# A state-space scan on four engines: elementwise products on pairs of steps instead of single steps

**Profile.** The page is one execution under the profiler, slowest core; times in us unless marked ns, Lnnn a source line. Parts: engine busy times, 40 slices in busy tenths (PEclk is TensorE's granted clock), DMA queues, the critical chain, the costliest instruction groups (busy, mean ns, idle before and its releaser), DMA issues. The chain is left out here.

```text
span 11161.3 us, 125264 instructions
## 1 busy us (share of the span) xinstructions
PE 9223.0 (83%) x28836; PEld 3747.7 (34%) x28836; DVE 9380.1 (84%) x9102; ACT 6684.2 (60%) x10154; POOL 7987.1 (72%) x4118
## 2 busy tenths in 40 slices
PE   3788888888888888888888888888868999999997
PEld 1222222222222222222222222222225555555554
DVE  5999899998999889999999999998966777777775
ACT  3677667666677766767667776766743333333332
POOL 2888888888888888888888888888862333333332
PEclk9899999999999999999999999999989999999998
DMA  5343433434333343343434334343330011011010
GB/s 171 84 103 90 100 96 94 108 96 102 92 95 98 92 101 92 98 105 94 103 91 103 93 92 102 92 105 98 97 93 17 25 29 28 25 29 28 25 28 20
DMA packets 525406, 902.30 MB, mean 81 GB/s; under 512 B 65400, under 2 KB 203808, under 8 KB 522400
## 3 DMA queue, kind: packets, MB, share of 16 engines
q1 hardware_dynamic: 524576, 893.08, 31.6%
HBM read 545.76 MB, written 75.50 MB: 56 GB/s over the span
## 5 line engine op out<-in xcount | busy, mean ns | idle before, releaser
L956 POOL TENSOR_TENSOR hc<-h,cq 128x1024 f32<-128x1024 f32 x2048 | 4801.8, 2361 | 774.2 <-DVE h L814 620.3
L704 ACT ACTIVATE dA<-dt,A 128x512 f32<-128x512 f32 x4096 | 2782.1, 687 | 2327.1 <-DVE h L814 2286.2
L814 DVE TENSOR_TENSOR_SCAN h<-dA,state,dbx 128x512 f32<-128x512 f32 x3072 | 3731.7, 1266 | 275.6 <-ACT dA L704 272.8
L564 PE MATMUL yp<-hc,both 128*64 128x512 f32 x8192 | 2253.9, 646 | 972.9 <-POOL hc L956 972.1
L796 DVE TENSOR_TENSOR dbx<-u,bB 128x1024 f32<-128x1024 f32 x1536 | 1872.0, 1219 | 348.0 <-PE bB L554 210.1
L814 DVE TENSOR_TENSOR_SCAN h<-dA,state,dbp 128x512 f32<-128x512 f32 x1024 | 1255.5, 1268 | 91.4 <-POOL dbp L946 91.4
L946 POOL TENSOR_TENSOR dbp<-u,bq 128x1024 f32<-128x1024 f32 x512 | 1207.4, 2358 | 156.4 <-DVE h L814 98.2
L564 PEld LDWEIGHTS yp<-hc,both 128*64 128x64 f32 x8192 | 451.9, 139 | 2550.6 <-POOL hc L956 1673.1
L554 PE MATMUL bB<-dbc,sel 128*128 128x512 f32 x2048 | 1299.1, 720 | 3.4 <-DVE dbx L796 3.4
L1906 POOL TENSOR_TENSOR a_X<-a_X,a_qn 128x512 f32<-128x512 f32 x128 | 208.1, 1657 | 918.8 <-PE a_bc L1280 797.7
L1916 POOL TENSOR_TENSOR a_half<-a_l 128x256 f32<-128x256 f32 x256 | 188.4, 736 | 854.2 <-DVE a_l L1777 854.2
(11 more groups left out here) (244 smaller groups left out, 14393.2 us busy)
## 6 DMA issues: line engine op xcount, KB each, us to landing
cq<-cd SPq DMA_DIRECT2D x1024, 256.0 KB, 4.0
bq<-cd SPq DMA_DIRECT2D x1024, 128.0 KB, 4.2
dt<-dt SPq DMA_DIRECT2D x512, 256.0 KB, 4.4
u<-u SPq DMA_DIRECT2D x512, 256.0 KB, 4.8
xs<-in_x_dram SPq DMA_DIRECT2D x16, 2048.0 KB, 7.8
xn<-in_x_dram SPq DMA_DIRECT2D x32, 1024.0 KB, 5.4
xr<-in_x_dram SPq DMA_DIRECT2D x32, 1024.0 KB, 5.3
x<-xr SPq DMA_DIRECT2D x32, 1024.0 KB, 5.7
```

The lines of the kernel that those rows point to most:

```text
L564: ins = mm(yp[m * HALF:(m + 1) * HALF, s % 2, :], k["both"][:, :], hc[s % HR][:, m, :], start=False, stop=(s >= NS - 2))
L704: A(dA[:, m, :], dt2[q][:, s % 2, m, :], ACT.Exp, scale=k["A"][:, s % 2 * NM + m, s // 2:s // 2 + 1]).then_inc(dA_ready, 1)
L814: nc.vector.tensor_tensor_scan(h[s % HR][:, m, :], dA[:, m, :], src[:, m, :], start, ALU.mult, ALU.add).then_inc(scan_done, 1)
L956: tt(hc[s % HR][:, :, :], h[s % HR][:, :, :], cq[part % 2][:, kk % CPAIRS, :].unsqueeze(1).broadcast_to([P, NM, T]), ALU.mult).then_inc(hc ...
```

**Starting point.**

| what | value |
|---|---|
| median of three runs | 11161.97 us |
| the profiled execution | 11163.01 us |
| its span | 11161.3 us |
| VectorE (DVE) busy | 9380.1 us (84%) |
| TensorE (PE) busy | 9223.0 us (83%) |
| GpSimd (POOL) busy | 7987.1 us (72%) |
| ScalarE (ACT) busy | 6684.2 us (60%) |

**Computes.**

```python
D_STATE = 16; D_INNER = 256          # per chunk of 128 channels
dt = softplus(dt_proj(dbc[..., :DT_RANK]) + dt_proj_b)
A = -exp(A_log)
def step(h, inp):
    dt_t, B_t, C_t, x_t = inp
    dA = exp(dt_t[:, :, None] * A)
    h = dA * h + (dt_t * x_t)[:, :, None] * B_t[:, None, :]
    y = einsum('bds,bs->bd', h, C_t)
    return h, y
_, ys = lax.scan(step, h0, (dt, B, C, xc))
y = (ys + xc * D_param) * silu(z)
```

**Change tried.** A pair of steps (2kk and 2kk+1) becomes one unit for `drive`, `weigh` and `total`: each elementwise operation covers 2048 columns rather than 1024. `h`, `hc` and `dbx` have two buffers of a pair each, `dbp` one; the scans and the decays stay one of 512 columns each. GpSimd makes the products with B for pairs 1, 4 and 7 of the eight, in the third chunk of a block only for pair 6; its first product of a piece is issued before its last weighing of the piece ahead. Step size and input are made, and copied to both halves of the partitions, in two halves. `sq` loses a buffer and shares the residual's. The last column of `h` is kept once a pair. The diff, cut:

```diff
 HALF = P // 2
 NPAIR = NS // 2
 CPAIRS = 2
 CPARTS = NPAIR // CPAIRS
-CSTEPS = 2 * CPAIRS
-POOL_STEPS = (3, 6, 8, 15)
-POOL_AT = (0, 4, 6, 13)
+
+
+
+POOL_PAIRS = ((1, 4, 7), (1, 4, 7), (6,), (1, 4, 7))
+POOL_AT = ((-1, 2, 5), (-1, 2, 5), (3,), (-1, 2, 5))
 LN = 2
...
-        dbx = [sb(f"dbx{j}", [P, NM, T]) for j in range(2)]
-        dbp = sb("dbp", [P, NM, T])
-        h = [sb(f"h{j}", [P, NM, T]) for j in range(HR)]
+        dbx = [sb(f"dbx{j}", [P, 2, NM, T]) for j in range(2)]
+        dbp = sb("dbp", [P, 2, NM, T])
+        h = [sb(f"h{j}", [P, 2, NM, T]) for j in range(2)]
         cq = [sb(f"cq{j}", [P, CPAIRS, T]) for j in range(2)]
-        bq = sb("bq", [P, len(POOL_STEPS), T])
-        hc = [sb(f"hc{j}", [P, NM, T]) for j in range(HR)]
+        bq = sb("bq", [P, max(len(a) for a in POOL_PAIRS), T])
+        hc = [sb(f"hc{j}", [P, 2, NM, T]) for j in range(2)]
...
-        YG_DVE, OUT_DVE, REL_DVE, EP_DVE, EQ_DVE = 3, 6, 10, 14, 15
-        LOST_POOL, DT_POOL, U_POOL, ROWS_POOL = 8, 10, 10, 11
-        SCALED1_POOL, SCALED2_POOL, HALO_IN_POOL, HALO_OUT_POOL = 1, 4, 7, 12
-        TOTAL = [[], [(1, NS - 2), (1, NS - 1)], [], [(0, 0), (0, 1)], [], [(0, 2), (0, 3)]] + [
-            [(0, t - 2)] for t in range(6, NS)]
-        ND = NS - len(POOL_STEPS)
...
+        YG_DVE, OUT_DVE, REL_DVE, EP_DVE, EQ_DVE = 3, 6, 10, 15, 15
+
+        LOST_POOL, DT_POOL, ROWS_POOL = 4, 5, 5
+        SCALED1_POOL, SCALED2_POOL, HALO_IN_POOL, HALO_OUT_POOL = 0, 1, 3, 6
+        TOTAL = {1: (1, NPAIR - 1), **{2 * kk + 3: (0, kk) for kk in range(NPAIR - 1)}}
...
-            def spread(g, kk, q):
...
+            def spread(i, rel, kk):
+
+                if kk in POOL_PAIRS[rel % KT]:
+                    return
+
+                need(pe, dbx_ready, by_dve(i, rel, kk) - 1)
+                mm(bB[turn(rel, kk)][:, :], k["sel"][:, kk, :], dbc[rel % 2][:, :], start=True, stop=True).then_inc(B_ready, 1)
 
             def skip_term(g, q):
                 need(pe, yg_ready, g)
                 for m in range(NM):
                     mm(yp[:, m, :], k["ddiag"][:, m, :], xc[q][:, m, :], start=True, stop=False)
 
-            def total(g, s):
-                need(pe, hc_ready, NS * g + s + 1)
-                for m in range(NM):
-                    ins = mm(yp[m * HALF:(m + 1) * HALF, s % 2, :], k["both"][:, :], hc[s % HR][:, m, :],
-                             start=False, stop=(s >= NS - 2))
+            def total(g, kk):
+                need(pe, hc_ready, NPAIR * g + kk + 1)
+                for f in range(2):
+                    for m in range(NM):
+                        ins = mm(yp[m * HALF:(m + 1) * HALF, f, :], k["both"][:, :], hc[kk % 2][:, f, m, :],
+                                 start=False, stop=(kk == NPAIR - 1))
                 ins.then_inc(hc_used, 1)
...
-            def drive(n, s, ch, g):
-
-                if s == 0:
-                    dve.wait_ge(u_ld, 64 * (g + 1))
-                if s % 2 == 0 or s - 1 in POOL_STEPS:
-                    dve.wait_ge(B_ready, NPAIR * g + s // 2 + 1)
-                need(dve, scan_done, NM * (n - 1))
-                b = (ND * ch + by_dve(s)) % 2
-                tt(dbx[b][:, :, :], u2[ch % 2][:, s % 2, :, :], bB[s // 2 % 2][:, :].unsqueeze(1).broadcast_to([P, NM, T]),
-                   ALU.mult).then_inc(dbx_ready, 1)
...
+            def drive(kk, i, rel, g):
+
+                if kk == 0:
+                    for hf in range(2):
+                        dve.wait_ge(u_ld[hf], 64 * (g + 1))
+                dve.wait_ge(B_ready, by_dve(i, rel, kk) + 1)
+
+                need(dve, scan_done, NM * (NS * g + 2 * kk - 2))
+                tt(dbx[turn(rel, kk)][:, :, :, :].rearrange("p f m t -> p (f m) t"),
+                   u2[rel % 2][:, :, :, :].rearrange("p f m t -> p (f m) t"),
+                   bB[turn(rel, kk)][:, :].unsqueeze(1).broadcast_to([P, 2 * NM, T]), ALU.mult).then_inc(dbx_ready, 1)
+
+            def scans(n, s, i, ch, at):
+
+                kk, f = s // 2, s % 2
+                if kk in POOL_PAIRS[ch % KT]:
+                    dve.wait_ge(dbp_ready, by_pool(i, ch, kk + 1))
                     src = dbp
                 else:
-                    dve.wait_ge(dbx_ready, ND * g + by_dve(s) + 1)
-                    src = dbx[(ND * ch + by_dve(s)) % 2]
-                need(dve, st_saved, n - HR + 1)
-                need(dve, hc_ready, n - HR + 1)
+                    dve.wait_ge(dbx_ready, by_dve(i, ch, kk + 1))
+                    src = dbx[turn(ch, kk)]
+                if f == 0:
+
+                    need(dve, st_saved, NPAIR * (CH * i + ch) + kk - 1)
+                    need(dve, hc_ready, NPAIR * (CH * i + ch) + kk - 1)
                 for m in range(NM):
                     dve.wait_ge(dA_ready, NM * n + m + 1)
-                    col = s % 2 * NS + m * NPAIR + s // 2
+                    col = f * NS + m * NPAIR + kk
                     start = k["state"][:, bass.ds(at, 1), col:col + 1].rearrange("p a b -> p (a b)")
-                    nc.vector.tensor_tensor_scan(h[s % HR][:, m, :], dA[:, m, :], src[:, m, :], start,
+                    nc.vector.tensor_tensor_scan(h[kk % 2][:, f, m, :], dA[:, m, :], src[:, f, m, :], start,
                                                  ALU.mult, ALU.add).then_inc(scan_done, 1)
...
-                    if s < NS - 1:
-                        if s + 1 not in POOL_STEPS:
-                            drive(n + 1, s + 1, ch, g)
-                    elif after:
-                        drive(n + 1, 0, ch + 1, g + 1)
-                    scans(n, s, ch, g, i % PAIRS * CH + ch)
+                    scans(n, s, i, ch, i % PAIRS * CH + ch)
+                    if s % 2 == 0 and s < NS - 2 and s // 2 + 1 not in POOL_PAIRS[ch % KT]:
+                        drive(s // 2 + 1, i, ch, g)
+                    if s == NS - 1 and after:
+                        drive(0, i, ch + 1, g + 1)
...
-            def step_size(g, i, rel):
...
-                tt(dt[:, :, :], dt[:, :, :], lost[:, :, :], ALU.add).then_inc(dt_ready, 1)
-
-            def step_input(g, q):
-                pool.wait_ge(dt_ready, g + 1)
-                need(pool, u_ld, 64 * g)
-                tt(u[:, :, :], dt[:, :, :], xc[q][:, :, :], ALU.mult).then_inc(u_ready, 1)
-
-            def drive(g, q, a):
-                s = POOL_STEPS[a]
+                tt(dt[:, hf, :], dt[:, hf, :], lost[:, hf, :], ALU.add).then_inc(dt_ready, 1)
+
+            def step_input(g, q, hf):
+                pool.wait_ge(dt_ready, 2 * g + hf + 1)
+                need(pool, u_ld[hf], 64 * g)
+                tt(u[:, hf, :], dt[:, hf, :], xc[q][:, hf, :], ALU.mult).then_inc(u_ready, 1)
+
+            def drive(g, i, rel, a):
...
-                need(pool, scan_done, NM * (NS * (g if a else g - 1) + POOL_STEPS[a - 1] + 1))
-                tt(dbp[:, :, :], u2[q][:, s % 2, :, :],
-                   bq[:, a, :].unsqueeze(1).broadcast_to([P, NM, T]), ALU.mult).then_inc(dbp_ready, 1)
-
-            def weigh(n, g, s):
-
...
+                need(pool, scan_done, NM * (NS * g + 2 * POOL_PAIRS[rel % KT][a - 1] + 2 if a else
+                                            NS * (g - 1) + 2 * POOL_PAIRS[(rel - 1) % KT][-1] + 2))
+                tt(dbp[:, :, :, :].rearrange("p f m t -> p (f m) t"), u2[rel % 2][:, :, :, :].rearrange("p f m t -> p (f m) t"),
+                   bq[:, a, :].unsqueeze(1).broadcast_to([P, 2 * NM, T]), ALU.mult).then_inc(dbp_ready, 1)
+
+            def weigh(g, kk):
+
+                part = kk // CPAIRS
+                if kk % CPAIRS == 0:
                     pool.wait_ge(c_ld[part % 2], 32 * (CPARTS // 2 * g + part // 2 + 1))
-                need(pool, hc_used, n - HR + 1)
-                pool.wait_ge(scan_done, NM * (n + 1))
-                tt(hc[s % HR][:, :, :], h[s % HR][:, :, :], cq[part % 2][:, kk % CPAIRS, :].unsqueeze(1).broadcast_to([P, NM, T]),
-                   ALU.mult).then_inc(hc_ready, 1)
+                need(pool, hc_used, NPAIR * g + kk - 1)
+                pool.wait_ge(scan_done, NM * (NS * g + 2 * kk + 2))
+                tt(hc[kk % 2][:, :, :, :].rearrange("p f m t -> p (f m) t"), h[kk % 2][:, :, :, :].rearrange("p f m t -> p (f m) t"),
+                   cq[part % 2][:, kk % CPAIRS, :].unsqueeze(1).broadcast_to([P, 2 * NM, T]), ALU.mult).then_inc(hc_ready, 1)
...
-                for ch, s, before, after in steps(first, last):
...
-                    for a in range(len(POOL_STEPS)):
-                        if s == POOL_AT[a]:
-                            drive(g, ch % 2, a)
-                    weigh(NS * g + s, g, s)
...
-                    if after and s == LOST_POOL:
-                        rounded_off(g + 1)
-                    if after and s == DT_POOL:
-                        step_size(g + 1, i, ch + 1)
-                    if after and s == U_POOL:
-                        step_input(g + 1, 1 - ch % 2)
...
+                    for kk in range(NPAIR):
```

(122 more changed lines are left out.)

76 lines of the change are left out of this document (30 added, 46 removed).

**Forecast.** No engine was taken as saturated; a loop of GpSimd operations, step size and scans bounded a piece at about 62.6 us, 0.6 us under 63.2, so 128 x 0.6 = 77 us less: 11,085 us, between 10,860 and 11,370 us.

**After the run.** Run time went up by 4.5%.

The changed kernel takes 11670.39 us (median of 4 runs, 11669.77 to 11676.23) beside 11165.29 us of the kernel before on the same chip: 1.0454 times as long, with a 95% interval of 1.0435 to 1.0472, or 505 us more. The predicted 11,085 us and its range up to 11,370 us are both missed, and the direction too.

The account below looks back on a forecast made before the run.

Parts of the forecast that it names:

- VectorE's gain of 2.2 us a piece: State-space stage: twelve VectorE products of 1219 ns become 5.5 on average of 2260 ns, 14.6 us against 12.4 us per piece.
- 280 forecast: 128 pieces x 2.2 us, the fall in time if all of VectorE's gain came through, which the prediction didn't expect.
- what the rows had said: Durations forecast from profile rows: 2260 ns for VectorE's 2048-column product with one operand in PSUM, 4545 ns for GpSimd's operation.
- the length of the loop: Five GpSimd operations of 4.5 us, step size, scans of five pairs with products: about 62.6 us per piece, 0.6 us less.
- the right chain: Late in a piece GpSimd does step size and input (about 5 us), a product and a weighing, some 14 us; VectorE waits.
- About 4 us of VectorE's wait for GpSimd at pair 7: Late in a piece, VectorE's counted wait for the last of GpSimd's step size, input, product and weighing: about 4 us.
- The other side: Strongest way to a slower kernel: the loop includes ScalarE's interruptions, 64.5 us per piece, 11,330 us; chance of slower 0.38.
- ScalarE's interruptions: Scans already wait 244 us for decays; pairs whose product GpSimd makes leave ScalarE no slack between scans.
- GpSimd's share of busy time: GpSimd busy 88.2% of the period before; its work per piece was forecast to go from 47.2 to 47.7 us, no gain.

**Why the prediction was wrong.**

- **The main cause.** GpSimd's third product with B stands ahead of the weighing of pair 5, in the stretch where GpSimd has also to make the next piece's step size and input. That weighing then starts 9.6 us after the step size on average; in the third chunk of a block, which has no product at this place, it is 5.1 us. TensorE, which takes its products in program order in these traces, holds the sum of pair 5, and behind it the next piece's row of B and the layer norms' means and projections, all of which VectorE or ScalarE needs next. With the product moved behind that weighing and nothing else changed the kernel took 11342.8 us, not 11670.4 us: 328 of the 505 us. With the product given back to VectorE it took 11213.5 us: 457 us back; the remaining 49 us belong to the rest of the change.
- **The way goes through TensorE's queue; this is read from the traces.** In the kernel after, TensorE works for 12 us without a gap from the end of pair 5's weighing, through that sum, the row and two means or projections; in the three chunks that have the product, VectorE or ScalarE waits for these results before the next piece's first scan. From the end of that weighing to that scan it is 13.2 us on average in the kernel after, 13.1 to 13.9 us in the six kernels made from it for the experiments, and 13.7 us from the last weighing of pair 5 in the kernel before. The weighing itself ends 13.0 us after the step size in the kernel after, and 9.7 us with the product moved or given back (all averages over 100 pieces). With the product moved, all of the gain lies between pair 7's first scan and the next piece's first (12.0 to 9.4 us). The chunks agree: against the kernel before, the period of a piece grew by 4.7, 4.5 and 7.3 us in the three chunks of a block that have the product there, and by 0.6 us in the third, which has not. VectorE's waits for TensorE alone don't prove it. They fell from 2.2 to 0.3 us a piece with the product moved, but were 2.6 us with the third product cut and the gate's projections issued sooner, in a kernel of 11284.1 us.
- **VectorE's gain of 2.2 us a piece came.** Its busy time fell from 57.3 to 55.3 us a piece (257 us over the span, 280 forecast), and the operations lasted what the rows had said, 4528 ns on GpSimd and 2267 ns on VectorE. The Trainium skill (GPSIMD Engine Reference, section 3.1) gives 4497 ns on GpSimd and 2293 ns on VectorE for an elementwise addition of 2048 columns in float32; the trace agrees with both for the multiplications here.
- **The step that failed is the length of the loop.** The prediction followed GpSimd's operations and the scans round and came to "about 62.6 us per piece"; it is 67.5 us. (Its listed terms, 22.5 us of GpSimd's operations, 5 us of step size, 25.3 us of scans and the products, make 61.8 us with four products of VectorE and 64.1 us with five.) It had the right chain, some 14 us of step size, input, product and weighing ahead of pair 7: 14.5 us were measured in the piece shown. But it let only pair 7's scans wait for the end of that chain, as if the weighing had no other reader. It has one, TensorE's sum, and the queue behind that, 12 us of products, was put at nothing. The run with the product moved behind the weighing tells the two readers apart: there pair 7 starts 14.5 us after the step size as before, so the scans gain nothing, and yet the period falls from 67.5 to 64.8 us.
- **About 4 us of VectorE's wait for GpSimd at pair 7: the size was off, and the place.** In the kernel after VectorE waits for GpSimd 1.4 us a piece in all. VectorE is late itself, since it waits 5.2 us for the decays of step 13, in part behind ScalarE's gate. When the gate's projections were issued sooner, the wait for GpSimd rose to 3.7 us, near the forecast 4 us, and the time stayed (11688.8 us). This wait isn't nothing, though: with the product behind the weighing pair 7 still starts 14.2 us after the step size on average, with the product given back to VectorE 12.9 us, and that run is another 129 us faster.
- **The other side was named, at the wrong price.** The prediction gave 11,330 us for the case that ScalarE's interruptions join the loop. They did grow, from 2.2 to 7.7 us of waiting for decays a piece, but the gate's part of it is no cause: taking 2.7 us away, with the gate's projections issued sooner, gained nothing (11688.8 us), and 1.8 us with the third product cut neither (11284.1 against 11283.5 us). Another part follows from the main cause: behind the second chunk of a block the next piece's first scan waits 4.2 us for its decays, as ScalarE itself waits for a mean in TensorE's queue. Idle time is booked on whoever ended last, and here several chains end close together.
- **GpSimd's share of busy time misled in both directions.** It is 84% in the stretch from 1000 to 8000 us (5888.9 of 7000 us), lower than before (88%). With the third product cut and as much work added behind the weighing of pair 5 the kernel took 11398.0 us, 272 us less than the change; with the cut alone it was 387 us less. So most of that loss is where the product stands, not that GpSimd does it.
- **Left open.** TensorE's order alone was not changed to let the means pass ahead of the sum of pair 5, so its part is read from traces and not from a run. Nor was it shown what makes the last 49 us. With the product given back to VectorE, the period of a piece is 63.8, 61.2, 66.0 and 64.6 us in the four chunks of a block, against 63.4, 61.5, 66.2 and 61.9 us before: the loss sits in the fourth. Why there, no run shows.

**What to carry to other kernels.**

Before work is put on an engine that looks free, list all readers of the result that stands behind it in that engine's order, and for a reader that works in program order (TensorE here) also what stands behind that reader. A wait at the top of the profile is a suspect and not yet a cause: issue what ends it sooner, and see whether the time moves or only the name of what is waited for. With larger operations, one operation more in a chain costs a whole large one (4.5 us here, not 2.4), so the order within the chain counts for more.

**What the runs showed of the hardware.**

TensorE pays twice for waiting. Windows of the kernel after, with the busy times of the five engines and the granted clock (the first figure behind POOL's): the sum of pair 4, behind 6.6 us without a matrix product, those 6.6 us themselves, and a sum that follows on other products:

```profile
4018.20:4021.80 3.60, 3.60 (x9) 0.76 (x9) 2.52 (x3) 3.59 (x7) 3.39 (x3) 0.50 0.26 59
4011.50:4018.10 6.60, 0.00 (x0) 0.00 (x0) 6.60 (x6) 6.07 (x8) 6.58 (x2) 0.84 0.20 50
4112.30:4114.10 1.80, 1.80 (x9) 0.42 (x9) 1.80 (x2) 1.78 (x3) 1.80 (x1) 1.00 0.91 200
```

In TensorE's timeline such a sum takes 3.68 us at a granted clock of 0.50 (1.2 GHz) and 1.94 us at 1.00 (2.4 GHz). So a sum that GpSimd holds back is also slower when it comes, and all that stands behind it in the queue comes later still. Over the stretch the granted clock fell from 0.92 to 0.88. With the product moved behind the weighing it was 0.90; there TensorE idles 3.9 us ahead of the sum of pair 5, not 8.1 us, and the sum takes 3.2 us, not 3.7 us (averages of the three chunks with the product). No run tested by itself what the clock adds to the time.
